# A graph network on one core: wider steps and another order of transfers in the first node pass, zero fill of a table moved to three edge passes

## The diff under test

The first node pass takes steps of 1024 nodes: 98 blocks instead of 196, with buffers, statistics and PSUM banks of twice the width, and its edge gathers in 128-row pieces, four in a step instead of two. Of the eight tiles of x1 in a step ScalarE makes five and VectorE three (before: three and one of four). SyncE issues the stores of the step first, and only then waits for the readers of x and issues the load. The two large memsets of the on-chip arena that opened the pass are gone; a small zero tile is made in the preparation instead. The zeroing of the readout table leaves this pass: one 256 KB store in each step of the first edge pass (layer 0), two in each step of the attention-logits pass, and one in each step of the attention-sums pass.

```diff
+                at = [arena[:, (self.used + 2 * i) * G:(self.used + 2 * i + 2) * G] for i in range(n)]
+                self.used += 2 * n
...
+        zeros = sb("zeros", [P, G])
...
+                    pool.memset(zeros[:], 0.0).then_inc(zeroed, 1)
...
@@ -577,7 +593,7 @@
 
             return sem(f"{name}_step_done")
 
-        def sp_program(sp, step_done, name, groups, loads, stores, steps, first_full, end_full, freed=()):
+        def sp_program(sp, step_done, name, groups, loads, stores, steps, first_full, end_full, freed=(), stores_first=False):
 
 
 
@@ -600,10 +616,9 @@
 
             def body(t, u):
                 await_step(sp, t * ALL, step_done)
-                for s in freed:
-                    sp.wait_ge(s, t * ALL + ALL)
-                sp.sem_inc(sp_waited, 1)
-                start_loads(t, u)
+                if not stores_first:
+                    sp.sem_inc(sp_waited, 1)
+                    start_loads(t, u)
                 if isinstance(t, int):
                     await_stores(u)
                 for lag, ring, place in stores:
@@ -611,6 +626,11 @@
                     if not isinstance(t, int) or 0 <= b < groups:
                         of, to = place(ring[(u - lag) % 4], b)
                         sp.dma_start(to, of).then_inc(stored.add(u % 2), 16)
+                if stores_first:
+                    for s in freed:
+                        sp.wait_ge(s, t * ALL + ALL)
+                    sp.sem_inc(sp_waited, 1)
+                    start_loads(t, u)
                 if not isinstance(t, int):
                     await_stores(u)
                 loaded.wait(sp, (u - 1) % 2)
@@ -730,6 +750,13 @@
         def load_rows(table):
             return lambda buf, b: (buf, group_rows(table, b))
 
+        def load_wide(table):
+            return lambda buf, b: (buf, wide_rows(table, b))
+
+        def clear_readout(part):
+
+            return 0, [zeros[:]] * 4, lambda buf, b: (buf, group_rows(readout, b * UNROLL + part))
+
         def load_edges(table, width=D):
             return lambda buf, b: (buf[:, 0:K * width].rearrange("p (k f) -> p k f", k=K), edge_rows(table, b))
...
+            x, x1, x2, y1 = (new.wide(4) for _ in range(4))
+            x1t, hr = (new.wide(2) for _ in range(2))
+            b_x1t, b_h, b_lin = bank[0:2], bank[2:4], [bank[4:6], bank[6:8]]
             step_done = engines_done("na")
...
             var_ready, root_ready = sem("na_var"), sem("na_root")
...
-            C = 2 * K
-            shifts = [sb(f"na_shift{i}", [P, C]) for i in range(2)]
-            early = sb("na_early_shift", [P, C])
-            cleared, spare_cleared = sem("arena_cleared"), sem("spare_rows_cleared")
+            FIRST_HALF = 2
+            ON_ACT = 5
+            C = 2 * W
+            n_stats = sb("na_stats", [P, C, 6])
+            n_gap, n_spread, n_gap2, n_var, n_root, n_inverse, n_product, n_factor, early = (
+                sb(f"na_{n}", [P, C]) for n in ("gap", "spread", "gap2", "var_sum", "root_of", "inverse", "product",
...
             LAST = 8
-            STEPS = NODE_GROUPS + LAST
...
+            STEPS = WIDE_GROUPS + LAST
+            RANGE = full_range(WIDE_GROUPS, LAST, 3)
+
+            def place_edges(parity_and_buf, step):
+
+                q, buf = parity_and_buf
+                return (buf.rearrange("p (h f) -> p h f", h=2),
+                        edge_x[q][bass.ds((step - q) * P, 2 * P), :].rearrange("(h p) f -> p h f", p=P))
...
-                    sp.wait_ge(cleared, 2)
                     for i in range(2):
                         sp.dma_start(readout[N + i * G:N + (i + 1) * G, :].rearrange("(p k) f -> p (k f)", k=K),
-                                     zeros).then_inc(spare_cleared, 16)
-                    sp_program(sp, step_done, "na", NODE_GROUPS, [(0, x, load_rows(v["x"]))],
-                               [(0, [zeros] * 4, load_rows(readout)), (3, x1, load_rows(tables[0])),
-                                (8, x2, load_rows(tables[1])), (2, halves, place_half)], STEPS, *RANGE,
-                               freed=(x_read_act, x_read_dve))
+                                     zeros[:]).then_inc(spare_cleared, 16)
+                    sp_program(sp, step_done, "na", WIDE_GROUPS, [(0, x, load_wide(v["x"]))],
+                               [(3, x1, load_wide(tables[0])), (8, x2, load_wide(tables[1])),
+                                (2, edge_rows_at, place_edges)], STEPS, *RANGE,
+                               freed=(x_read_act, x_read_dve), stores_first=True)
                     sp.wait_ge(spare_cleared, 32)
...
-                    pool.memset(arena[:, RING // 2 * G:], 0.0).then_inc(cleared, 1)
                     pool.sem_inc(step_done, 1)
...
                     def body(t, u):
                         await_step(pool, t * ALL, step_done)
-                        if not isinstance(t, int) or t < NODE_GROUPS:
-                            index, now = (src_index, dst_index)[u // 2], index_now[0][:, 2 * u:2 * u + 2]
-                            pool.tensor_copy(now, index[:, bass.ds(t - u + u % 2 * 2, 2)]).then_inc(indexed, 1)
+                        if not isinstance(t, int) or t < WIDE_GROUPS:
+                            index, now = (src_index, dst_index)[u % 2], index_now[u % 2][:, 0:K]
+                            pool.tensor_copy(now, index[:, bass.ds((t - u % 2) * 2, K)]).then_inc(indexed, 1)
                             copies[0] += 1
                             pool.wait_ge(indexed, copies[0] + copies[1])
                             pool.sem_inc(pool_checked, 1)
-                            for k in range(2):
+                            for k in range(K):
                                 pool.indirect_dma_start(
-                                    out=halves[u][1][:, k * P:(k + 1) * P], out_offset=None, in_=v["x"],
+                                    out=edge_rows_at[u][1][:, k * P:(k + 1) * P], out_offset=None, in_=v["x"],
                                     in_offset=bass.IndirectOffsetOnAxis(ap=now[:, k:k + 1],
                                                                         axis=0)).then_inc(gathered.add(u % 2), 16)
                         gathered.wait(pool, (u - 1) % 2)
                         pool.sem_inc(step_done, 1)
 
-                    pool.wait_ge(cleared, 2)
...
                     def norm_tile(to, of, k, at, u):
-                        c = at * K + k
-                        return act.activation(tiles(to)[k], tiles(of)[k], ACT.Identity,
+                        c = at * W + k
+                        return act.activation(tiles_of(to)[k], tiles_of(of)[k], ACT.Identity,
                                               bias=shifts[(u - 1) % 2][:, c:c + 1],
-                                              scale=rstd[(u - 1) % 2][:, c:c + 1])
+                                              scale=n_rstd[(u - 1) % 2][:, c:c + 1])
 
                     def body(t, u, on):
                         await_step(act, t, step_done)
                         if on(2):
-                            for k in range(K - 1):
+                            for k in range(ON_ACT):
                                 last = norm_tile(x1[(u - 2) % 4], x[(u - 2) % 4], k, 0, u)
                             last.then_inc(x_read_act, ALL)
                         else:
                             act.sem_inc(x_read_act, ALL)
                         act.wait_ge(var_ready, t + ALL)
-                        act.activation(root[:, 0:C], var[0][:, 0:C], ACT.Sqrt).then_inc(root_ready, ALL)
+                        act.activation(n_root[:], n_var[:], ACT.Sqrt).then_inc(root_ready, ALL)
                         if on(7):
-                            for k in range(K):
+                            for k in range(W):
                                 norm_tile(x2[(u - 7) % 4], y1[(u - 7) % 4], k, 1, u)
                         if on(3):
+                            act.wait_ge(x1t_out, t + FIRST_HALF)
+                            act.activation(half(x1t[u % 2], 0), b_x1t[0][:], ACT.Copy)
                             act.wait_ge(x1t_out, t + ALL)
-                            act.activation(x1t[u % 2], b_x1t[:], ACT.Copy)
+                            act.activation(half(x1t[u % 2], 1), b_x1t[1][:], ACT.Copy)
                         if on(4):
+                            act.wait_ge(h_out, t + FIRST_HALF)
+                            act.activation(half(hr[u % 2], 0), b_h[0][:], ACT.Relu, scale=1.0 - OUT_SLOPE)
                             act.wait_ge(h_out, t + ALL)
-                            act.activation(hr[u % 2], b_h[:], ACT.Relu, scale=1.0 - OUT_SLOPE).then_inc(step_done, 1)
+                            act.activation(half(hr[u % 2], 1), b_h[1][:], ACT.Relu,
+                                           scale=1.0 - OUT_SLOPE).then_inc(step_done, 1)
                         else:
                             act.drain()
                             act.sem_inc(step_done, 1)
 
-                    act.wait_ge(cleared, 2)
-
```

(127 more changed lines are left out.)

## The computation

```python
x = _layernorm(x + _L0_gnn_ref(x, L0_gnn_W, L0_gnn_b, edge_index))   # max over edges; 0 without edges
x = _layernorm(x + _L1_gnn_ref(x, edge_index, ..., Wl, bl, Wr, br, att, bias))  # attention, self loops
x = _layernorm(x + _L2_gnn_ref(x, edge_index, W_sim, ...))
x = _layernorm(x + _L3_gnn_ref(x, edge_index, edge_attr_64, ...))
return x

def _L2_gnn_ref(x, edge_index, W_sim, b_sim, w_vec, b_vec, W1, b1, W2, b2):
    weights = jax.nn.sigmoid((jnp.tanh(x @ W_sim + b_sim) @ w_vec + b_vec)[:, 0])
    row, col = edge_index[0], edge_index[1]
    msg = x[col] * weights[col][:, None]
    readout = jax.ops.segment_sum(msg, row, num_segments=x.shape[0])
    return x + jax.nn.relu(readout @ W1 + b1) @ W2 + b2
```

## Baseline

| | before |
|---|---|
| median of 3 executions | 4499.82 us (4491.64 to 4501.31) |
| profiled execution, its own time | 4497.08 us |
| profiled execution, span of the trace | 4495.4 us |
| busy share of the span: PE, DVE, ACT, POOL | 70%, 75%, 59%, 66% |
| DMA traffic, mean rate | 829.17 MB, 184 GB/s |
| first node pass: first and last zero store of its steps issued | at 72.6 and 941.1 us |
| mean granted TensorE clock over the span | 0.917 |

### Profiler output for the unedited kernel

One profiled execution on the slowest core, in us unless ns is written; L12 is line 12 of the kernel. 1 busy time (PEld: TensorE's weight loads), 2 busy tenths in 40 slices (PEclk: granted clock), 3 DMA queues, 4 the chain that ended last, 5 costly groups with the idle time before them and its releaser, 6 DMA issues. The chain is left out here.

```text
span 4495.4 us, 84726 instructions
## 1 busy us (share of the span) xinstructions
PE 3162.3 (70%) x17271; PEld 2170.7 (48%) x17271; DVE 3375.8 (75%) x14813; ACT 2636.4 (59%) x6483; POOL 2960.6 (66%) x3448
## 2 busy tenths in 40 slices
PE   2666666666637755675787758888888888587883
PEld 1655655544322213433666635555555555354442
DVE  6888888877753447775666649999989999587777
ACT  2888888863314433443222238888888888465553
POOL 3444444438877733774666648888888888667776
PEclk9999999988969988986888879999999999799887
DMA  3888888867745536763555445566555564554441
GB/s 110 290 295 295 294 294 296 296 222 234 227 146 176 173 103 196 220 213 108 106 104 104 76 117 193 196 199 198 195 194 195 196 199 166 150 152 134 135 133 46
DMA packets 621515, 829.17 MB, mean 184 GB/s; under 512 B 103644, under 2 KB 306698, under 8 KB 621399
## 3 DMA queue, kind: packets, MB, share of 16 engines
q1 hardware_dynamic: 542998, 716.90, 49.7%
q0 software_dynamic: 78400, 111.04, 10.3%
HBM read 445.33 MB, written 386.98 MB: 185 GB/s over the span
## 5 line engine op out<-in xcount | busy, mean ns | idle before, releaser
L564 PE MATMUL bank<-ident,arena 128*128 128x128 f32 (+1 forms) x4508 | 720.0, 301 | 974.3 <-SPq L617 325.2
L564 PEld LDWEIGHTS bank<-ident,arena 128*128 128x128 f32 (+1 forms) x4508 | 531.4, 150 | 1272.5 <-SPq L617 330.8
L839 ACT ACTIVATE arena<-arena,na_shift,rstd 128x128 f32<-128x128 f32 x1372 | 568.0, 481 | 126.6 <-SPq L617 115.2
L489 DVE BATCH_NORM_STATS2 stats<-arena 128x6 f32<-128x128 f32 x2548 | 542.3, 276 | 3.9 <-ACTq L1255 2.5
L664 POOL DMA_INDIRECT arena<-state,index_now x392 | 395.3, 1008 | 193.6 <-issue 111.9
L811 POOL DMA_INDIRECT arena<-in_x_dram,index_now x392 | 374.9, 956 | 224.2 <-POOL index_now L806 158.3
L678 POOL DMA_INDIRECT state<-arena,put_now x392 | 408.4, 1042 | 150.4 <-issue 100.7
L1114 DVE BATCH_NORM_STATS2 bank<-arena 128x6 f32<-128x128 f32 x2352 | 503.2, 284 | 0.1
L687 POOL DMA_INDIRECT readout<-arena,add_now x196 | 318.4, 1624 | 216.5 <-issue 102.5
L1087 ACT ACTIVATE arena<-arena,shift,rstd 128x128 f32<-128x128 f32 x784 | 321.1, 484 | 0.0
L1003 POOL TENSOR_TENSOR arena<-arena,n_beta 128x512 f32<-128x512 f32 x196 | 249.8, 1275 | 86.5 <-DVE rstd L1163 73.8
(11 more groups left out here) (309 smaller groups left out, 8285.6 us busy)
## 6 DMA issues: line engine op xcount, KB each, us to landing
state<-arena SPq DMA_DIRECT2D x588, 256.0 KB, 3.1
readout<-arena SPq DMA_DIRECT2D x198, 256.0 KB, 2.3
arena<-in_x_dram SPq DMA_DIRECT2D x196, 256.0 KB, 3.2
arena<-readout SPq DMA_DIRECT2D x196, 256.0 KB
arena<-state SPq DMA_DIRECT2D x196, 256.0 KB
out_dram<-arena SPq DMA_DIRECT2D x196, 256.0 KB, 3.0
arena<-goes_on SPq DMA_DIRECT2D x147, 256.0 KB, 4.8
arena<-dst_state SPq DMA_DIRECT2D x98, 256.0 KB, 3.2
```

What stands on the lines that cost most here:

```text
L489: dve.bn_stats(stats[:, at * K + k, :], tile)
L564: last = pe.transpose(to[0:width, k * P:(k + 1) * P], of[:, k * width:(k + 1) * width], ident[:])
L839: return act.activation(tiles(to)[k], tiles(of)[k], ACT.Identity, bias=shifts[(u - 1) % 2][:, c:c + 1], scale=rstd[(u - 1) % 2][:, c:c + 1])
```

## Forecast, written ahead of the run

The prediction took ScalarE to set the first node pass's widened steps. Its terms, -110 us for that pass, -17 for the memset and +20 for moved zeros, gave -107 us: 4393 us, range 4335 to 4445 us.

## Measured

Faster: a run takes 3.7% less time than it did.

| | before | after |
|---|---|---|
| median | 4498.35 us (4 executions) | 4333.18 us (4 executions, 4321.99 to 4334.87) |
| ratio, 95% interval | | 0.9627, 0.9612 to 0.9642 |
| span of the trace | 4495.4 us | 4333.1 us |

A forecast was written before the change was run, and what follows sets the result against it.

The forecast's parts named there:

- the pass would be set by ScalarE once widened: First node pass: with stores first and twice the width, ScalarE sets the step, with 7.3 us of work for 1024 nodes.
- the wide step would be 7.6 us: First node pass: 7.3 us of ScalarE plus about 0.3 us between steps, for 1024 nodes, against 8.88 us before.
- 0.3 us between steps: First node pass: about 0.3 us between wide steps, added to ScalarE's 7.3 us.
- an allowance for the drain: First node pass: 98 blocks save about 125 us, taken as 110 us for a longer drain.
- SyncE's chain set the old step and stores first would take it away: First node pass: SyncE's signal ends 0.59 us of idle ScalarE time per 4.44 us step; stores first removes this chain.
- VectorE would need less than the wide step: First node pass: VectorE's 3.80 us a step includes 1.72 us of doubling statistics; small operations stay single, needing under 7.6 us.
- less traffic keeps the wide step free of the transfers: First node pass: traffic falls from 2.61 to 2.09 MB, 275 GB/s at 7.6 us, under the rate already reached.
- the moved zeros would cost about 20 us in the edge passes: Three edge passes: 51.4 MB of zeros move in and delay GpSimd's gathers, an estimated 20 us.
- the large memsets would save about 17 us: Ahead of the first node pass: the arena memset of 16.7 us goes, counted as 17 us saved.

## Afterwards

### Why the prediction was wrong in size

The main cause of the measured 165 us is the width of the steps in the first node pass. With the old 512-node steps, the new order of transfers and the moved zero stores together left the pass at 862 us (903 before); the change, with steps of 1024 nodes, brought it to 745 us. A step of 1024 nodes takes 7.16 us, twice a step of 512 took 8.88. Of the 117 us between 862 and 745, 34 belong to the tile of x1 that goes from ScalarE to VectorE: with the old split of tiles the pass in steps of 1024 nodes took 779 us, so the width alone gave 83.

- **That the pass would be set by ScalarE once widened: right.** In the changed kernel ScalarE is busy for 199 of 200 us. Giving it back one tile of x1 a step (six of eight instead of five) made the step 7.57 us, one tile longer, and the kernel 31.5 us slower.
- **That the wide step would be 7.6 us: this is the term that was mis-sized.** The prediction took 7.3 us of ScalarE's work and 0.3 us between steps. Measured were 7.13 us of work and 0.03 us between steps, 7.16 us in all. The 0.3 us stands in the prediction without a row of its own: ScalarE's gaps before were waits for SyncE, and in the wide step ScalarE ends last itself and begins its next step at once (504.29 to 504.32 us). And of the two old steps' work of 7.72 us not only the moved tile of 0.4 us falls away, but 0.59 us; the rest, among it the second square root operation of a step pair (193 ns each), was left out of the sum. Over 98 steps 0.44 us is 43 us; with an allowance for the drain that was some 6 us too large, the node pass gave 159 us where 110 were forecast. This 49 us is most of the 60 us by which 4333 us lies under the forecast of 4393, just below its range.
- **That SyncE's chain set the old step and stores first would take it away: right, but worth 36 us in the old steps, and nothing beside the width.** With stores first alone, in steps of 512, the pass lost 36 us of 903; with the load first again, in steps of 1024, the kernel took 4331 us, the same as the change. But the step of 512 nodes did not fall to ScalarE's 3.86 us of work: it fell to 4.23 us, where by the trace VectorE's chain ends last (no run shortened that chain in steps of 512). The row of VectorE, busy for 171 of 200 us or 3.80 us a step, hid it, because the four waits of some 0.07 us between its dependent small operations are not counted as busy; with them its chain is 4.1 us.
- **That VectorE would need less than the wide step: right, and this is why the width pays.** Twice the nodes leave the number of VectorE's small operations as it is: on 8 columns one took some 160 to 200 ns, on 16 columns some 170 to 235 ns. That a VectorE operation on on-chip memory pays a cost per instruction that does not grow with its size is what the Trainium skill says (VectorE: DVE Perf Modes, on the TRN2 errata); these durations agree with it. So VectorE's 4.1 us for 512 nodes did not double: in the wide step it took some 6.84 of the 7.16 us and ended 0.3 us ahead of ScalarE, though it makes three tiles of x1 there against one in each old step. The 34 us of the moved tile come from this slack. In steps of 512 nodes without SyncE's chain VectorE ended last already; no run moved a tile there.
- **That less traffic keeps the wide step free of the transfers: not needed.** With the zero stores put back into the wide steps the transfers carried 365 GB/s, and the pass took 746 us against 745. So moving them bought nothing here.
- **That the moved zeros would cost about 20 us in the edge passes: right in the sum (21.6 us), not in its spread.** 18.9 us fell on the logits pass, which has two of the four stores: GpSimd sets its step, and its gather instructions took 1102 instead of 1021 ns beside 247 instead of 173 GB/s of traffic, and 1012 ns with the stores taken out again. Whether the bytes or the number of the stores slow the gathers, no run separates. The layer-0 pass and the sums pass, one store each, differ by 2.0 and 0.7 us, no more than they differ between kernels without these stores. The kernel with the zeros kept in the wide steps took 4315.9 us, some 17 us less than the change.
- **That the large memsets would save about 17 us: near enough.** The pass begins 21.2 us earlier: VectorE's memset of 16.7 us, which began only at 51.4 us, is gone, and the pass opens at 46.9 us.

The second node pass, which the change leaves alone, was 5.5 us shorter in the changed trace. Over the traces of all kernels it took 1227.8 to 1234.5 us, and among those with steps of 1024 nodes alone as much, so this difference cannot be laid to any part of the change.

### What to carry to other kernels

When all engines step together, find the engine that ends the step last, then the one behind it with its waits counted in, not its busy time: removing the first gains only the distance to the second, here 0.21 us of a step of 4.44 us. Operations whose time hardly depends on their size cost about half as much for each node when the step is doubled, and the slack that this opens is worth using to rebalance the tiles. Work that costs nothing where it stands, such as stores beside an engine-bound step, is not made cheaper by moving it to a pass where another engine's gathers feel the traffic.

### What the runs showed of the hardware

The same pass was seen with the transfers at 294 GB/s and a share of 0.89, at 308 and 0.91, at 292 and 0.83, and at 365 GB/s and 1.00. Dividing rate by share gives 330 and 338 GB/s for the two with blocks of 256 KB and 352 for the first of the two with blocks of 512 KB: each is below the 365 GB/s that the pass then carried with a zero store of 512 KB added to each step. So the share was no measure of the room that was left. The Trainium skill names about 358 GB/s as the limit of HBM for one core, half of a stack's 716 GB/s for each of two cores (DMA: Bandwidth & Descriptors, Specifications). This kernel runs on one core; the 365 GB/s of its pass lie slightly above that figure, and the measurement decides.
